# A multi-head attention kernel: the row maximum of the softmax, read from the scores, is replaced by a bound worked out from the norms of queries and keys

## What was changed

Both the row maximum and the bookkeeping for each tile go out of the statistics pass. A new function `emit_mhat` computes, before the head's statistics pass, a bound on each row's scores: the norm of the query row times the largest norm among the head's keys (with the scale, and a factor of 1.05 under the root). It squares K and Q on VectorE, sums the squares over dimensions by matmuls with a column of ones, takes the largest key norm by four reductions over a single partition, spreads it by a matmul, and multiplies it in as the right-hand side of 32 matmuls of one column; ScalarE takes the root by a logarithm and an exponential. For the first head it stands behind `prep(0)`, for all others behind `prep(h + 1)`, that is ahead of the output pass of head h in each engine's program. In the statistics pass the exponential uses that bound as its bias. It is split: the whole 512-column blocks before the diagonal one wait for the scores alone, the last block waits for the mask as well. The logarithm and the three small VectorE instructions are done once per head on 16 columns instead of once per tile.

```diff
+        kpesq_pending = [True]
...
+        sq_all = rsb("sq_all", [128, S], BF16)
+        sq_pe = rsb("sq_pe", [64, S], BF16)
+        kpesq = rsb("kpesq", [64, S], BF16)
+        neg_mh = rsb("neg_mh", [128, 32], F32)
...
+        def emit_mhat(h, pm):
+            hb = h % 2
+            if kpesq_pending[0]:
+                kpesq_pending[0] = False
+                E("vector", lambda e: e.tensor_mul(
+                    out=kpesq[0:64, :], in0=kpeT_aug[0:64, :], in1=kpeT_aug[0:64, :]),
+                  waits=[(c_tkpe_ev, c_tkpe_ev.n)], inc=c_mv)
+            E("vector", lambda e, hb=hb: e.tensor_mul(
+                out=sq_all[:], in0=KnT[hb][:], in1=KnT[hb][:]),
+              waits=[(c_mq, c_mq.n), (c_c1_ev, c_c1_ev.n), (c_mv, c_mv.n)], inc=c_mv)
+            ksq_mark = c_mv.n
+            rm_marks = {}
+            for c in range(4):
+                roff = 1024 + 512 * (c % 2)
+                tw = [(c_mv, ksq_mark)] + (list(pm[0:2]) +
+                                           [(c_sdone, c_sdone.n),
+                                            (c_statT_ev, c_statT_ev.n)] if c < 2 else
+                                           [(c_mv, rm_marks[c - 2])])
+                E("tensor", lambda e, c=c, roff=roff: e.matmul(
+                    out=psB[0:1, roff:roff + 512], lhsT=ones_col[:],
+                    rhs=sq_all[:, c * 512:(c + 1) * 512], start=True, stop=False),
+                  waits=tw)
+                E("tensor", lambda e, c=c, roff=roff: e.matmul(
+                    out=psB[0:1, roff:roff + 512], lhsT=ones_col[0:64, :],
+                    rhs=kpesq[0:64, c * 512:(c + 1) * 512], start=False, stop=True),
+                  inc=c_mt)
+                E("vector", lambda e, c=c, roff=roff: e.reduce_max(
+                    out=maxk2[:, c:c + 1], in_=psB[0:1, roff:roff + 512], axis=AX.X),
+                  waits=[(c_mt, c_mt.n)], inc=c_mv)
+                rm_marks[c] = c_mv.n
+            E("vector", lambda e: e.reduce_max(
+                out=maxk2[:, 4:5], in_=maxk2[:, 0:4], axis=AX.X),
+              waits=[(c_mv, c_mv.n)], inc=c_mv)
+            E("vector", lambda e: e.tensor_scalar(
+                out=mkbf[:], in0=maxk2[:, 4:5], scalar1=SCALE * SCALE * 1.05,
+                scalar2=None, op0=ALU.mult),
+              waits=[(c_mv, c_mv.n)], inc=c_mv)
+            E("tensor", lambda e: e.matmul(
+                out=psB[:, 1024:1025], lhsT=ones1[:], rhs=mkbf[:],
+                start=True, stop=True),
+              waits=[(c_mv, c_mv.n)], inc=c_mt)
+            E("vector", lambda e: e.tensor_copy(out=scale_col[:], in_=psB[:, 1024:1025]),
+              waits=[(c_mt, c_mt.n)], inc=c_mv)
+            sc_mark = c_mv.n
+            E("vector", lambda e, hb=hb: e.tensor_mul(
+                out=sq_all[:], in0=QnT[hb][:], in1=QnT[hb][:]),
+              waits=[(c_mt, c_mt.n), (c_bn_ev, c_bn_ev.n)], inc=c_mv)
+            E("vector", lambda e, hb=hb: e.tensor_mul(
+                out=sq_pe[0:64, :], in0=QpeT_aug[hb][0:64, :], in1=QpeT_aug[hb][0:64, :]),
+              waits=[(c_tq_ev, c_tq_ev.n)], inc=c_mv)
+            qsq_mark = c_mv.n
+            for qt in range(NT):
+                E("tensor", lambda e, qt=qt: e.matmul(
+                    out=psB[:, 1040 + qt:1041 + qt],
+                    lhsT=sq_all[:, qt * 128:(qt + 1) * 128], rhs=scale_col[:],
+                    start=True, stop=False),
+                  waits=([(c_mv, qsq_mark)] if qt == 0 else []))
+                E("tensor", lambda e, qt=qt: e.matmul(
+                    out=psB[:, 1040 + qt:1041 + qt],
+                    lhsT=sq_pe[0:64, qt * 128:(qt + 1) * 128], rhs=scale_col[0:64, :],
+                    start=False, stop=True),
+                  inc=(c_mq if qt == NT - 1 else None))
+            E("scalar", lambda e, hb=hb: e.activation(
+                out=neg_mh[:, hb * 16:(hb + 1) * 16], in_=psB[:, 1040:1056], func=AF.Ln),
+              waits=[(c_mq, c_mq.n)], inc=c_sc)
+            E("scalar", lambda e, hb=hb: e.activation(
+                out=neg_mh[:, hb * 16:(hb + 1) * 16],
+                in_=neg_mh[:, hb * 16:(hb + 1) * 16], func=AF.Exp, scale=0.5),
+              waits=[(c_sc, c_sc.n)], inc=c_sc)
+            E("vector", lambda e, hb=hb: e.tensor_scalar(
+                out=neg_mh[:, hb * 16:(hb + 1) * 16],
+                in0=neg_mh[:, hb * 16:(hb + 1) * 16], scalar1=-1.0,
+                scalar2=None, op0=ALU.mult),
+              waits=[(c_sc, c_sc.n)], inc=c_mv)
+            return (c_mv, c_mv.n)
+
+
         head_dmas(0, first=True)
         otw_at = {}
         prep_marks, prep_psA = prep(0, slot_marks["A"] + slot_marks["B"], slot_marks["B"])
+        mh_ready = emit_mhat(0, prep_marks)
 
         for h in range(NH):
             hb = h % 2
+            if h > 0:
+                mh_ready = mh_next
@@ -744,31 +836,48 @@
                 E("vector", lambda e, qt=qt, ps=ps: e.tensor_tensor(
                     out=ps[:, qt * 128:(qt + 1) * 128], in0=ps[:, qt * 128:(qt + 1) * 128],
                     in1=diag[:], op=ALU.add),
-                  waits=[(c_s, c_s.n)], inc=c_v)
-                E("vector", lambda e, qt=qt, ps=ps, krange=krange: e.reduce_max(
-                    out=stat1[:, 11:12], in_=ps[:, 0:krange], axis=AX.X, negate=True),
-                  waits=[(c_v, c_v.n)], inc=c_smax)
-                E("scalar", lambda e, ps=ps, krange=krange: e.activation(
-                    out=ptpool[:, 0:krange], in_=ps[:, 0:krange], func=AF.Exp,
-                    bias=stat1[:, 11:12], accum_out=stat1[:, 12:13]),
-                  waits=[(c_smax, c_smax.n)], inc=c_sdone)
+                  waits=[(c_s, c_s.n)], inc=c_smax)
+                b0 = (qt * 128) // 512 * 512
+                if b0 > 0:
+                    E("scalar", lambda e, qt=qt, hb=hb, ps=ps, b0=b0: e.activation(
+                        out=ptpool[:, 0:b0], in_=ps[:, 0:b0], func=AF.Exp,
+                        bias=neg_mh[:, hb * 16 + qt:hb * 16 + qt + 1],
+                        accum_out=stat_sa[:, hb * 16 + qt:hb * 16 + qt + 1]),
+                      waits=[(c_s, c_s.n), (c_sdone, c_sdone.n)] +
+                            ([mh_ready] if qt == 4 else []),
+                      inc=c_sc)
+                E("scalar", lambda e, qt=qt, hb=hb, ps=ps, b0=b0, krange=krange: e.activation(
+                    out=ptpool[:, b0:krange], in_=ps[:, b0:krange], func=AF.Exp,
+                    bias=neg_mh[:, hb * 16 + qt:hb * 16 + qt + 1],
+                    accum_out=stat_sb[:, hb * 16 + qt:hb * 16 + qt + 1]),
+                  waits=[(c_smax, c_smax.n), (c_sdone, c_sdone.n)] +
+                        ([mh_ready] if qt == 0 else []),
+                  inc=c_sdone)
                 sdone_at[qt] = (c_sdone, c_sdone.n)
-                E("scalar", lambda e: e.activation(
-                    out=stat1[:, 13:14], in_=stat1[:, 12:13], func=AF.Ln),
-                  waits=[(c_sdone, c_sdone.n)], inc=c_sln)
-                sw = [(c_sln, c_sln.n), (c_smax, c_smax.n)]
-                if qt == 0:
-                    sw.append((c_statT, c_statT.n))
-                E("vector", lambda e: e.tensor_sub(
-                    out=stat1[:, 14:15], in0=stat1[:, 11:12], in1=stat1[:, 13:14]),
-                  waits=sw, inc=c_v)
-                E("vector", lambda e, qt=qt: e.tensor_copy(
-                    out=stat_h[:, qt:qt + 1], in_=stat1[:, 14:15]),
-                  waits=[(c_v, c_v.n)], inc=c_v)
-                E("vector", lambda e, qt=qt: e.tensor_sub(
-                    out=stat_h[:, 16 + qt:16 + qt + 1], in0=stat1[:, 14:15],
-                    in1=stat_h[:, qt:qt + 1]),
-                  waits=[(c_v, c_v.n)], inc=c_stat)
+
+            E("vector", lambda e, hb=hb: e.memset(stat_sa[:, hb * 16:hb * 16 + 4], 0.0),
+              inc=c_v)
+            E("vector", lambda e, hb=hb: e.tensor_add(
+                out=stat_sa[:, hb * 16:(hb + 1) * 16],
+                in0=stat_sa[:, hb * 16:(hb + 1) * 16],
+                in1=stat_sb[:, hb * 16:(hb + 1) * 16]),
+              waits=[(c_sdone, c_sdone.n), (c_v, c_v.n)], inc=c_v)
+            E("scalar", lambda e, hb=hb: e.activation(
+                out=stat_sb[:, hb * 16:(hb + 1) * 16],
+                in_=stat_sa[:, hb * 16:(hb + 1) * 16], func=AF.Ln),
+              waits=[(c_v, c_v.n)], inc=c_sc)
+            E("vector", lambda e, hb=hb: e.tensor_sub(
+                out=stat_sa[:, hb * 16:(hb + 1) * 16],
+                in0=neg_mh[:, hb * 16:(hb + 1) * 16],
+                in1=stat_sb[:, hb * 16:(hb + 1) * 16]),
+              waits=[(c_sc, c_sc.n)], inc=c_v)
+            E("vector", lambda e, hb=hb: e.tensor_copy(
+                out=stat_h[:, 0:16], in_=stat_sa[:, hb * 16:(hb + 1) * 16]),
+              waits=[(c_v, c_v.n), (c_statT, c_statT.n)], inc=c_v)
+            E("vector", lambda e, hb=hb: e.tensor_sub(
+                out=stat_h[:, 16:32], in0=stat_sa[:, hb * 16:(hb + 1) * 16],
+                in1=stat_h[:, 0:16]),
```

(14 more changed lines are left out.)

## The computation

```python
q = _rmsnorm(hidden_states @ Wqa, q_a_ln_w) @ Wqb
...
kv = _rmsnorm(compressed_kv, kv_a_ln_w) @ Wkvb
...
query = jnp.concatenate([q_nope, q_pe], axis=-1)
key = jnp.concatenate([k_nope, jnp.broadcast_to(k_pe, (bsz, NH, q_len, D_ROPE))], axis=-1)
attn = jnp.einsum('bhqd,bhkd->bhqk', query, key) * scale
causal = jnp.triu(jnp.ones((q_len, q_len), bool), k=1)
attn = jnp.where(causal, -jnp.inf, attn)
attn = jax.nn.softmax(attn.astype(jnp.float32), axis=-1).astype(query.dtype)
out = jnp.einsum('bhqk,bhkd->bhqd', attn, v)
```

## Where the time went without the edit

| what | value |
|---|---|
| time, median of 3 runs | 8070.07 us (8055.89 to 8135.69) |
| profiled execution, its own time | 8133.46 us |
| profiled execution, span of the slowest core | 8131.9 us |
| busy share: PE, DVE, ACT | 58%, 25%, 28% |
| chain that ended last: PE, ACT, DVE, DMA, issue | 40%, 20%, 17%, 9%, 9% |
| costliest lines of that chain | DVE L748 8%, ACT L751 8%, PE L614 5%, PE L373 5%, ACT L822 5% |
| mean granted TensorE clock, all cores | 0.701 to 0.711 |

### One profiled run, no edit

How to read it: one execution, slowest core, us unless ns; L and a number is a source line. 1 busy time by engine, 2 the same in 40 slices (tenths; PEclk the granted TensorE clock), 3 DMA queues, 4 the chain that set the end, 5 groups by cost and what they waited for, 6 DMA issues and landing times.

```text
span 8131.9 us, 66958 instructions; the slowest of 8 cores (8022.4 to 8131.9 us)
## 1 busy us (share of the span) xinstructions
PE 4694.8 (58%) x20288; PEld 1856.1 (23%) x20288; DVE 2029.5 (25%) x4337; ACT 2314.7 (28%) x4569; POOL 209.6 (3%) x300
## 2 busy tenths in 40 slices
PE   3554555556565563955645555565656556549556
PEld 1222212112121121422212222121212212114222
DVE  2322332232232321300023222323223232313000
ACT  1211333334334342111112203343443433311111
POOL 0000010000000000000000000000000000000000
PEclk8767767667666675967766776676766667668677
DMA  3002366666300004321130021000000000043211
GB/s 80 26 26 31 75 135 138 138 134 133 66 15 17 11 14 96 145 98 62 57 79 32 21 35 28 11 15 17 15 17 15 17 11 15 10 127 120 93 62 57
DMA packets 288229, 466.63 MB, mean 57 GB/s; under 512 B 138257, under 2 KB 224401, under 8 KB 251025
## 3 DMA queue, kind: packets, MB, share of 16 engines
q0 software_dynamic: 88704, 199.77, 13.4%
q1 hardware_dynamic: 185362, 203.86, 8.1%
q10 hardware_dynamic: 13824, 58.73, 1.8%
HBM read 401.75 MB, written 100.66 MB: 62 GB/s over the span
## 4 chain that ended last, share of the span: by engine, by line
PE 40%; ACT 20%; DVE 17%; DMA 9%; issue 9%; another core or an unknown queue 2%; DVEq 1%; SPq 1%; ACTq 1%; POOL 0%; POOLq 0%
DVE stat L748 8%; ACT ptpool L751 8%; PE psA L614 5%; PE psA L373 5%; ACT ptpool L822 5%; PE psA L843 3%; PE psA L1039 3%; PE psB L1039 3%; PE psA L910 3%; PE psB L910 3%; DMA stage_w_u<-wkvb 3%; PE psB L806 3%; DMA r1f_u<-r_s 2%; PE psB L811 2%
## 5 line engine op out<-in xcount | busy, mean ns | idle before, releaser
L822 ACT ACTIVATE ptpool<-psB 128x512 bf16<-128x512 f32 (+3 forms) x1280 | 655.7, 532 | 703.4 <-PE psB L811 681.5
L732 PE MATMUL psA<-KnT_u,QnT_u 128*128 128x512 bf16 (+2 forms) x640 | 258.9, 528 | 792.3 <-ACT ptpool L751 762.3
L843 PE MATMUL psA<-ptpool,Vh_u 128*128 128x512 bf16 (+3 forms) x1280 | 394.6, 358 | 314.3 <-DVE ptpool L829 215.0
L732 PE MATMUL psB<-KnT_u,QnT_u 128*128 128x512 bf16 (+1 forms) x640 | 286.8, 572 | 420.1 <-ACT ptpool L751 420.1
L373 PE MATMUL psA<-wa_bf,ln1T_u 128*128 128x512 bf16 x1536 | 474.2, 423 | 67.0 <-DVE ln1T_u L346 48.4
L751 ACT ACTIVATE ptpool<-psB,stat 128x256 bf16<-128x256 f32 (+7 forms) x256 | 312.5, 1221 | 689.2 <-DVE stat L748 689.2
L806 PE MATMUL psB<-QnT_u,KnT_u 128*128 128x512 bf16 (+3 forms) x1280 | 444.8, 359 | 83.4 <-ACT ptpool L822 65.5
L811 PE MATMUL psB<-QpeTa_u,kpeT_aug 66*128 66x512 bf16 (+3 forms) x1280 | 461.8, 361 | 0.0
L751 ACT ACTIVATE ptpool<-psA,stat 128x128 bf16<-128x128 f32 (+7 forms) x256 | 284.6, 1112 | 604.5 <-DVE stat L748 604.5
L614 PE MATMUL psA<-qa_nT,wqbnh_u 128*128 128x512 bf16 x1536 | 411.8, 437 | 37.8 <-ACT wkvbvh_u L595 37.8
L762 DVE TENSOR_TENSOR stat<-stat 128x1 f32<-128x1 f32 x512 | 81.6, 159 | 1317.2 <-ACT stat L756 1317.2
(11 more groups left out here) (135 smaller groups left out, 5808.5 us busy)
## 6 DMA issues: line engine op xcount, KB each, us to landing
acc_f<-fac POOLq DMA_DIRECT2D x128, 1024.0 KB, 8.1
xs_u<-x SPq DMA_DIRECT2D x32, 1024.0 KB, 4.8
xre_u<-x SPq DMA_DIRECT2D x32, 1024.0 KB, 4.8
r_s<-r1sb_u ACTq DMA_DIRECT2D x32, 1024.0 KB, 3.9
r1f_u<-r_s SPq DMA_DIRECT2D x32, 1024.0 KB, 6.7
out<-outsb_u SPq DMA_DIRECT2D x32, 1024.0 KB, 4.7
stage_w_u<-wqb SPq DMA_DIRECT2D x32, 768.0 KB, 5.0
stage_w_u<-wkvb SPq DMA_DIRECT2D x64, 256.0 KB, 3.2
```

The costliest lines, as they stand in the source:

```text
L732: E("tensor", lambda e, hb=hb, qt=qt, q0=q0, wd=wd, ps=ps: e.matmul(out=ps[:, q0:q0 + wd], lhsT=QnT[hb][:, qt * 128:(qt + 1) * 128], rhs=K ...
L822: E("scalar", lambda e, q0=q0, wd=wd, boff=boff, pto=pto: e.activation(out=ptpool[:, pto + q0:pto + q0 + wd], in_=psB[:, boff:boff + wd], ...
L843: E("tensor", lambda e, hb=hb, kt=kt, q0=q0, wd=wd, pto=pto: e.matmul(out=psA[:, q0:q0 + wd], lhsT=Vh[hb][:, kt * 128:(kt + 1) * 128], rhs ...
```

## A guess before measuring

Bound: the VectorE-ScalarE alternation in the statistics pass. Saving 29.5 us less 14.5 for the bound's chain nets 15 per head, 480 over 32 heads, a little more for the first head, less about 60 for clock: 7640 us, range 7350 to 7960.

## Measured

Faster: a run takes 5.3% less time than it did.

| | before | after |
|---|---|---|
| median of 10 runs each, us | 8124.74 | 7775.85 |
| lowest run, us | 8052.57 | 7620.45 |
| ratio after to before | | 0.9466, 95% interval 0.9379 to 0.9554 |

The change made the kernel 5.3% faster.

A forecast was written before the change was run, and what follows sets the result against it.

The forecast's parts named there:

- The alternation as the limit: Statistics pass: a chain alternating between VectorE and ScalarE binds, 5.84 us per exponential, 3.59 of it ScalarE idle behind the reduction.
- The saving: Statistics pass: falls from 66.5 to an estimated 37 us per head, a saving of 29.5 us.
- the two terms behind the 37 us: Statistics pass after the change: ScalarE's exponentials about 31 us, against TensorE's scores at 1.2 GHz, 29 us per head.
- The bound's cost: Between projections and output pass: the bound's chain lies in the open, TensorE stalls there, about 14.5 us per head.
- The first head: Start of the heads: the first head's chain hides behind weight loading, so a little more than 480 us is saved.
- The clock: Output pass: may start at half clock after 14 us with TensorE mostly idle, counted as about 60 us.
- The prediction's strongest case against itself: Output pass at 0.50 throughout loses about 12 us per head, bound's chain takes 20 us: time about 8150 us.

## Afterwards

### Why the prediction was right, and what it missed

The main cause of the outcome: the statistics pass lost 32 us per head, because both links of a loop between VectorE and ScalarE went, the row maximum and the bookkeeping of each tile; the bound that replaced the maximum gave back 17.4 us of it, because its chain stands in the open between projections and output pass. Putting a constant in place of the bound took the median span from 7591.1 to 7067.4 us, and moving the chain, whole, under the next head's weight load took it to 7201.6.

**The time.** 7640 us was predicted, in a range of 7350 to 7960. By the ratio 0.9466 and the 8070.07 us that the prediction started from, the change takes 7639 us; the lowest run took 7620.45. The direction and the size were right. That it came so close is in part luck, since errors of opposite sign cancel: over 32 heads the pass gave some 80 us more than forecast and the output pass cost 18 us less, while the bound's chain cost some 48 us more in the 30 heads where it stands behind projections, and the first heads 40 us that were not forecast.

**The alternation as the limit.** The prediction said that neither engine alone held the pass but a chain that went to and fro between them. With the true maximum of every tile kept and only the bookkeeping done once per head the pass fell from 66.5 to 45.8 us; with only the reductions out it fell to 44.4; with both out, the exponential split and a constant in place of the bound, it took 35.4. The two gains alone, 20.7 and 22.0, add to more than the 31.1 that they give together, since then a third limit is reached: at the end of a pass at the clock of 0.50 ScalarE waits 1.34 and 1.45 us for TensorE's scores. What the split alone is worth was not measured. The Trainium skill, Perfetto Trace Analysis, section Optimization Strategy, says to find the gaps between slices on an engine and the semaphore that each waits for. The trace agrees: the 3.59 us in which ScalarE waited for the reduction, and the mask that in the kernel without reductions came 0.62 us after its scores were there (1293.16 to 1293.78), showed what the busy shares of 25% and 28% did not.

**The saving.** 37 us were forecast for the pass, 34.5 were measured. The estimate took TensorE to stay at the clock level 0.50 of the stretch before. It does so in 75 of 128 heads, which take 36.9 us; in the other 53 the granted clock rises during the pass, and they take 31.1. These 53 are worth some 77 us of the time, which the prediction did not foresee. Of the two terms behind the 37 us, TensorE's scores were put at 29 us, and TensorE was busy for 31.66 of 37.00; ScalarE's exponentials were put at about 31 us, which was too much: ScalarE was busy for 23.35. At 0.50 it is TensorE, then, that sets the 36.9 us.

**The bound's cost.** 14.5 us were forecast and 16.3 measured (16.1 more than before). The term was sized a little too small. Two of its pieces had no price of their own: TensorE idles for 2.1 us before VectorE starts on the keys (1352.9 to 1355.0), and the 32 matmuls of one column take 3.7 us (1365.34 to 1369.05), 0.116 us each, with a new weight load of 128 columns ahead of every one. The products came out at the low end of the forecast 1.2 to 2.2 us, at 1.21 to 1.23. The Trainium skill, VectorE: DVE Perf Modes, section Side-by-side: where the cycles go for N=2048 bf16, gives about 1224 ns for two elements per cycle, and the trace agrees.

**The first head.** The prediction said that the first head's chain hides behind weight loading. This step failed: the chain's logarithm and exponential stand in ScalarE's program ahead of the scaling of the next head's weights, so that waits as well (on core 0 ScalarE sat idle for 21.86 us until the chain's logarithm at 885.49, and the scaling starts at 885.89). The first pass of the first sequence starts at 898.4 us in the mean of four cores instead of 878.7, that of the second is put off by 20.2, and the two sequences lose some 40 us.

**The clock.** The prediction counted 60 us for an output pass that starts at half clock. The output pass grew by 1.3 us per head, 42 us in all. One output pass at its start and a little later, by window on core 0:

```profile
core 0: us, PE busy (x) PEld busy (x) DVE busy (x) ACT busy (x) POOL busy (x), PEclk, DMA share, GB/s
1369.10:1372.70 3.60, 3.56 (x10) 0.79 (x9) 0.40 (x2) 1.93 (x5) 0.00 (x0) 0.50 0.88 182
1374.00:1376.00 2.00, 1.65 (x9) 0.55 (x7) 0.23 (x1) 1.12 (x3) 0.56 (x1) 1.00 0.02 4
```

In the first row the granted clock is 0.50 and matmuls of 512 columns start about 0.43 us apart (1369.45 to 1369.88), which is the 1.2 GHz level; in the second it is 1.00 and they start 0.22 apart (1374.22 to 1374.44), the 2.4 GHz level. In the chain before it TensorE had been busy for 8.12 of 16.20 us, at a mean granted clock of 0.61. The bound's logarithm and exponential on ScalarE hold nothing up here: the first exponential of this output pass (1370.23) waits for TensorE. All 120 output passes behind a chain on cores 0 to 3 start at 0.50 and reach 1.00 within 9 us; all 120 of the kernel before, on its cores 4 to 7, start at 1.00. The Trainium skill, TensorE: Matmul & The Clock Gate, section What's actually happening, says that the default state is throttled and that activity releases it; the start of the output pass agrees with that. The prediction's strongest case against itself, an output pass at 0.50 all through that loses 12 us per head behind a chain of 20 us, by which the time would have come to 8150 us, did not come.

**What it did not ask.** The prediction priced the change as one piece. Its own chain held a cheaper version: keeping the maximum, with the exponential whole, costs 10.4 us per head over having none (45.8 against 35.4), the bound 17.4 where it stands (16.1 for the chain and 1.3 in the output pass). With the maximum kept the kernel took 7419.19 us, against 7620.45 with the change.

### What to carry to other kernels

When two engines hand one tile to and fro, first look for instructions that stand in program order ahead of the next tile's work without being needed by it: doing the bookkeeping once per head alone gave 20.7 us per head here with no new work at all. Then price what replaces a removed step where it will stand: the same chain cost 524 us between two busy stages and 134 us under a weight load (median spans of 7591.1 and 7201.6, less 7067.4 without it). Two removals that each give some 21 us need not add, since the next limit is near.

### What the runs showed of the hardware that was not expected

By the profile TensorE can be busy without a break and stay at the low clock. Windows of core 0 of the changed kernel, all inside statistics passes: three stretches of one pass, then three of the next.

```profile
1305.00:1312.00 7.00, 6.85 (x18) 1.20 (x17) 1.20 (x4) 5.21 (x17) 0.88 (x1) 0.50 0.46 151
1312.00:1319.00 7.00, 7.00 (x19) 1.56 (x17) 0.90 (x3) 4.58 (x12) 0.00 (x0) 0.51 0.83 153
1320.00:1332.00 12.00, 7.18 (x32) 2.34 (x30) 1.95 (x9) 10.62 (x21) 1.24 (x2) 1.00 0.56 98
1440.00:1448.00 8.00, 8.00 (x21) 1.77 (x20) 1.14 (x4) 5.91 (x16) 0.66 (x1) 0.50 0.72 131
1448.00:1456.00 8.00, 8.00 (x21) 1.90 (x19) 0.90 (x3) 4.95 (x10) 1.11 (x2) 0.50 0.46 88
1456.00:1465.00 9.00, 8.91 (x22) 2.14 (x20) 0.60 (x2) 5.05 (x12) 0.88 (x1) 0.50 0.62 157
```

The first three rows are one pass, in which the clock rose from 0.50 to 1.00 after some 18 us; the last three are the next pass, where it stayed at 0.50 with TensorE busy for 24.91 of 25 us, its matmuls of 512 columns starting 0.40 to 0.43 us apart. The same code thus takes 31.40 or 37.00 us. On cores 0 to 3 the clock rose in 53 of 128 passes: in 23 of them 14.9 to 15.1 us after the pass's first exponential, in 30 of them 17.3 to 17.9 us after it, and at no other place. In the kernel before, with TensorE busy for 32.12 of 66.50 us, it rose in none of 128. The Trainium skill, TensorE: Matmul & The Clock Gate, section What's actually happening, has activity release the throttle; the 53 agree with that, and the other 75, with the same instructions, do not. What decides between the two stays open.
